# Block-sparse attention: two half buffers for the scores of small units, and block maxima taken one PSUM bank at a time

## The chip, the cores and the metric

The kernel runs on the 8 cores of one Trainium2 chip. The metric is the device time of the slowest core, in microseconds, from start to end of one execution. Each core works on its own 1024 query tokens; no core waits for another inside the kernel.

## The reference, cut to what matters

Four sequences of 2048 tokens pass through one layer: attention, layer norm, a mixture of low-rank experts, layer norm. The part that matters here is the attention, in which each query sees only some of the keys:

```
scores = einsum('bhqd,bhkd->bhqk', q, k) / sqrt(128)
masked = where(k_pos <= q_pos, scores, NEG)
chunk_max = masked.reshape(b, 32, s, s // 16, 16).max(-1)
_, topk_idx = top_k(chunk_max, 8)                 # the 8 best chunks of 16 keys
allowed = causal & (in a top chunk | k_pos < 128 | k_pos > q_pos - 128)
attn = softmax(where(allowed, scores, NEG))
out  = einsum('bhqk,bhkd->bhqd', attn, v) ... @ wo.T
```

There are 32 query heads and 8 key/value heads, of 128 each.

## The kernel before

The kernel runs in stages, with a barrier between them: K and V projections, Q projections, attention, output projection, residual and layer norm, experts, layer norm. In the profiled execution the attention stage lies between about 1720 and 4290 us. The change touches only this stage.

**Units and heads.** The attention runs over 8 units i (128 queries each), and inside a unit over 32 heads h. Unit i sees Nk = 256 (i + 1) keys. The last W = min(384, Nk) of these may need the causal or recent-key rules and are called the border; the first nmid = Nk - W are the middle. So nmid is 0, 128, 384, 640, 896, 1152, 1408 and 1664 in units 0 to 7.

**PSUM.** psS holds the scores of one head: 2048 fp32 columns, 4 banks of 512. ptr0 and ptr1 (one bank each) take the transposes of the probabilities, ptrM the transpose of the mask, and pso the output of P times V.

**One head, in the order of the code.** TensorE: score matmuls into psS, 512 columns each (L367); each waits until its bank is free (bank_free: the exponential or the border add that last read it). Then, for the head before: transposes of Pn into ptr (L318), which ScalarE copies to PT (L324), and P times V into pso (L333). Then VectorE, for the present head: SBc = border scores plus the causal term (L378), chunk maxima of the middle into Cm straight from psS (L387), chunk maxima of the border from SBc (L389), the 8 largest (L393), the negated maximum ngm (L396), the threshold thr (L398), the comparison M01 (L400), a memset for the first 8 chunks (L402), the mask mnegb (L404). Next VectorE copies the output of the head before from pso to ou (L344) and makes the masked border SBf (L413, L416). TensorE transposes mnegb (L423), ScalarE copies it to mnT (L425), and TensorE adds the mask to the middle scores in psS by a matmul with the expansion matrix e16gb (L429). ScalarE takes the exponentials of the middle, one instruction per bank (L440), then of SBf (L447), each with a sum. VectorE adds the sums (zz, L454), takes the reciprocal (L456) and scales into Pn (L458). The transposes of this Pn are issued only after the score matmuls of the next head, so that TensorE's order is: scores of h+1, transposes and P times V of h, mask of h+1.

**Order between instructions.** All waits are written by hand. ST, SV and SS count the finished marked instructions of TensorE, VectorE and ScalarE. Nearly every VectorE instruction waits for VectorE's own last one (`p.w(vec, "SV")`). SBc also waits for the last score matmul of its head (ts). At the end of a unit the last head's transposes and P times V are done with nothing beside them, the output goes to memory by four DMAs on SyncE's queue (L468), and VectorE waits for them (QD, L470) before the next unit. zz waits for ScalarE's sums and for t_pt_last, the count reached by the transposes of the head before.

Of the kernel before, what the change touches and what calls it, by code (L numbers as in the profile page):

```python
# [6 lines left out]
F32 = mybir.dt.float32  # L7
# [49 lines left out]
def build(p: P):  # L57
# [212 lines left out]
    with contextlib.ExitStack() as s2:  # L270
# [20 lines left out]
        with contextlib.ExitStack() as sp:  # L291
            psS = sp.enter_context(nc.psum_tensor("psS", [128, 2048], F32))
            ptr = [sp.enter_context(nc.psum_tensor(f"ptr{j}", [128, 1024], BF16)) for j in range(2)]
            ptrM = sp.enter_context(nc.psum_tensor("ptrM", [128, 128], BF16))
            pso = sp.enter_context(nc.psum_tensor("pso", [128, 128], F32))
            bank_free = [("SV", 0)] * 4
# [3 lines left out]
            pend_o = None  # L300
            sv_oevac = 0
            t_av_prev = 0
            t_pt_last = 0

            def emit_pt_av(st):
# [4 lines left out]
                for g in range(ngr):  # L310
# [15 lines left out]
                    trg[j] = ("SS", ev[g])  # L326
                t_pt_last = p.cnt["ST"]
                for kt in range(ntile):
                    p.w(te, "SS", ev[kt // 8])
                    if kt == 0:  # L330
                        p.w(te, "SV", sv_oevac)
                    vsl = Vtm[:, kt * 1024 + kvh * 128: kt * 1024 + (kvh + 1) * 128]
                    ins = te.matmul(pso[:], vsl, PT[:, kt * 128:(kt + 1) * 128],  # L333
                                    start=(kt == 0), stop=(kt == ntile - 1))
# [4 lines left out]
            def emit_oevac(st):  # L339
                nonlocal sv_oevac  # L340
                (h, t_av) = st
                p.w(vec, "ST", t_av)
                p.w(vec, "SV")
                sv_oevac = p.inc(vec.tensor_copy(ou[:, h * 128:(h + 1) * 128], pso[:]), "SV")  # L344

            for i in range(NUNIT):
# [7 lines left out]
                while off < nmid:  # L354
                    n = min(512, nmid - off)
                    mid_banks.append((off // 512, off, n))
                    off += n
                for h in range(NH):
                    kvh = h // 4
                    qsl = Qfm[:, h * OWN + i * 128: h * OWN + (i + 1) * 128]  # L360
                    off = 0
                    while off < Nk:
                        n = min(512, Nk - off)
                        bank = off // 512
                        gs, gv = bank_free[bank]
                        p.w(te, gs, gv)
                        ins = te.matmul(psS[:, off:off + n], qsl,  # L367
                                        Kfm[:, kvh * S + off: kvh * S + off + n],
                                        start=True, stop=True)
                        off += n  # L370
                    ts = p.inc(ins, "ST")
                    if pend is not None:
                        pend_o = emit_pt_av(pend)
                        pend = None
                    p.w(vec, "ST", ts)
                    cneg = cnegB[:, i * 384: i * 384 + W]
                    p.w(vec, "SV")
                    p.inc(vec.tensor_add(SBc[:, 0:W], psS[:, nmid:Nk], cneg[:, 0:W]), "SV")  # L378
                    sv_sbc = p.cnt["SV"]
                    if nmid % 512 != 0:  # L380
                        bank_free[nmid // 512] = ("SV", sv_sbc)
                    for bank in range((nmid + 511) // 512, (Nk + 511) // 512):
                        bank_free[bank] = ("SV", sv_sbc)
                    if nmid > 0:
                        p.w(vec, "SV")
                        src = psS[:, 0:nmid].rearrange("p (c k) -> p c k", k=16)
                        p.inc(vec.tensor_reduce(Cm[:, 0:ncmid], src, AX.X, ALU.max), "SV")  # L387
                    p.w(vec, "SV")
# [30 lines left out]
                    if nmid > 0:  # L419
                        p.w(te, "SV", sv_mneg)  # L420
                        gs, gv = mnT_g
                        p.w(te, gs, gv)
                        tmt = p.inc(te.transpose(ptrM[:], mnegb[:], identb[:]), "ST")  # L423
                        p.w(sc, "ST", tmt)
                        ssm = p.inc(sc.copy(mnT[:], ptrM[:]), "SS")  # L425
                        mnT_g = ("SS", ssm)
                        p.w(te, "SS", ssm)
                        for (bank, off, n) in mid_banks:
                            ins = te.matmul(psS[:, off:off + n], mnT[:],  # L429
                                            e16gb[:, off:off + n], start=False, stop=True,  # L430
                                            skip_group_check=True)
                        t_mask = p.inc(ins, "ST")
                    else:
                        t_mask = p.cnt["ST"]
# [3 lines left out]
                    for (bank, off, n) in mid_banks:  # L438
                        p.w(sc, "SS")
                        ssv = p.inc(sc.activation(Ebuf[:, off:off + n], psS[:, off:off + n],  # L440
                                                  AF.Exp, bias=ngm[:, 0:1],
                                                  accum_out=zparts[:, zcol:zcol + 1]), "SS")
                        zcol += 1
                        bank_free[bank] = ("SS", ssv)
                    p.w(sc, "SV", sv_sbf)
# [451 lines left out]
```

How the kernel before makes its waits and increments, by code:

```python
    def inc(self, instr, name, k=1):  # L48
        instr.then_inc(self.sems[name], k)
        self.cnt[name] += k
        return self.cnt[name]
# [1 line left out]
    def w(self, eng, name, val=None):  # L53
        eng.wait_ge(self.sems[name], self.cnt[name] if val is None else val)
```

## Time and profile before

| what | value |
|---|---|
| median of the 2 runs shown | 6224.36 us (6219.68 and 6229.03) |
| the profiled execution | 6226.67 us, span 6225.0 us on core 2 |
| spans of the 8 cores | 6155.4 to 6225.0 us |
| mean granted clock of the cores | 0.662 to 0.666 |
| TensorE busy | 3090.0 us (50% of the span) |
| VectorE busy | 2021.8 us (32%) |
| ScalarE busy | 1058.4 us (17%) |
| share of the last chain | VectorE 27%, DMA 22%, TensorE 20%, issue 13%, ScalarE 11% |

The busy shares are means over stages of different kinds: the projections are fed by DMA, and the attention stage moves almost nothing. A time in the profile is in microseconds from the start of the span, and a line number is that of the code above. In the rows, PE is TensorE's matmuls, PEld its weight loads, DVE VectorE, ACT ScalarE. "Issue" in the chain is time in which an engine waited for nothing that the profile shows.

### The profile page before, as it was taken

The numbers are of one execution on the slowest core, as the hardware profiler recorded it, in microseconds if no ns is written. First come the engines' busy times: TensorE is split into PE (matmuls) and PEld (weight loads), VectorE is DVE, ScalarE is ACT, GpSimd is POOL, SyncE is SP. The second block draws the span as 40 slices with busy tenths as digits, with TensorE's granted clock in tenths as the row PEclk, the third lists the DMA queues.
The fourth block names the chain that finished last, engine by engine and source line by source line (L and its number), as shares of the span: only waits on it lengthen the run. The fifth ranks groups of instructions, "written<-read, shape, count | busy, mean of one in ns | idle before, by whom it ended". The sixth has DMA issues, their size and how long they took to land.

```text
span 6225.0 us, 55762 instructions; the slowest of 8 cores (6155.4 to 6225.0 us)
## 1 busy us (share of the span) xinstructions
PE 3090.0 (50%) x14003; PEld 1400.1 (22%) x14240; DVE 2021.8 (32%) x4597; ACT 1058.4 (17%) x2316; POOL 760.4 (12%) x1444
## 2 busy tenths in 40 slices
PE   5657665656512233444455555656777511275300
PEld 1222222222201111222222232333232211132100
DVE  1120002121265555555555454542000133211233
ACT  0000000000012222333333343442000022100011
POOL 2323332323200000000000000001221100121000
PEclk8989988888855555555555555556888855587655
DMA  8879886878700000000000000004777633473333
GB/s 130 128 106 138 130 136 101 125 107 125 109 1 7 7 1 7 1 7 1 7 1 1 8 1 7 1 1 90 166 169 163 144 122 122 118 162 64 83 117 115
DMA packets 408684, 471.04 MB, mean 76 GB/s; under 512 B 168064, under 2 KB 284800, under 8 KB 404032
## 3 DMA queue, kind: packets, MB, share of 16 engines
q0 software_dynamic: 207360, 252.27, 27.9%
q1 hardware_dynamic: 201024, 215.19, 11.1%
q8 instruction: 136, 2.23, 0.1%
q14 instruction: 164, 1.34, 0.1%
HBM read 652.41 MB, written 67.11 MB: 116 GB/s over the span
## 4 chain that ended last, share of the span: by engine, by line
DVE 27%; DMA 22%; PE 20%; issue 13%; ACT 11%; SPq 2%; DVEq 2%; another core or an unknown queue 2%; POOL 1%; ACTq 0%; POOLq 0%; PEldq 0%
DMA wqt<-wqT 6%; ACT Ebuf L440 5%; PE pw L497 5%; DVE Cm L387 4%; PE pq L238 3%; PE pk L160 3%; DMA wot<-woT 3%; DMA wkvt<-wkT 3%; ACT Ebuf L447 3%; PE psS L429 3%; DVE SBc L378 2%; DMA wkvt<-wvT 2%; DVE Cm L389 2%; DVE Pn L458 2%; PE pB L773 2%
## 5 line engine op out<-in xcount | busy, mean ns | idle before, releaser
L160 PE MATMUL pk<-xbt,wkvt 128*128 128x512 bf16 x2006 | 500.7, 396 | 197.5 <-DMA wkvt<-wkT 81.5
L238 PE MATMUL pq<-xot,wqt 128*128 128x512 bf16 x2008 | 505.5, 399 | 186.7 <-DMA wqt<-wqT 141.6
L497 PE MATMUL pw<-oft,wot 128*128 128x512 bf16 x2007 | 474.4, 392 | 173.6 <-DMA oft<-oscr 136.3
L318 PE MATMUL ptr<-identb,Pn 128*128 128x128 bf16 x2304 | 286.3, 307 | 518.7 <-DVE Pn L458 518.7
L488 POOL DMA_DIRECT2D wot<-woT x256 | 135.1, 528 | 3104.3 <-ACTq L97 2605.8
L333 PE MATMUL pso<-PT,Vtm 128*128 128x128 bf16 x2304 | 338.0, 265 | 254.1 <-ACT PT L324 106.4
L367 PE MATMUL psS<-Kfm,Qfm 128*128 128x512 bf16 (+1 forms) x624 | 319.2, 548 | 284.1 <-ACT Ebuf L440 278.3
L324 ACT COPY PT<-ptr 128x1024 bf16<-128x1024 bf16 (+3 forms) x384 | 294.2, 801 | 658.8 <-PE ptr L318 658.8
L318 PEld LDWEIGHTS ptr<-identb,Pn 128*128 128x128 bf16 x2304 | 225.5, 139 | 634.1 <-issue 634.1
L440 ACT ACTIVATE Ebuf<-psS,ngm 128x512 bf16<-128x512 f32 (+2 forms) x512 | 300.6, 587 | 309.2 <-PE psS L429 249.9
L447 ACT ACTIVATE Ebuf<-SBf,ngm 128x384 bf16<-128x384 f32 (+1 forms) x256 | 153.9, 601 | 1004.6 <-DVE SBf L416 983.8
L333 PEld LDWEIGHTS pso<-PT,Vtm 128*128 128x128 bf16 x2304 | 240.1, 104 | 371.5 <-issue 320.9
L238 PEld LDWEIGHTS pq<-xot,wqt 128*128 128x128 bf16 x2048 | 194.1, 101 | 500.2 <-issue 326.7
L160 PEld LDWEIGHTS pk<-xbt,wkvt 128*128 128x128 bf16 x2048 | 192.5, 100 | 504.5 <-issue 328.8
L497 PEld LDWEIGHTS pw<-oft,wot 128*128 128x128 bf16 x2048 | 198.8, 100 | 449.0 <-issue 244.2
L454 DVE TENSOR_REDUCE zz<-zparts 128x1 f32<-128x2 f32 (+4 forms) x256 | 39.9, 156 | 731.0 <-ACT Ebuf L447 455.8
L387 DVE TENSOR_REDUCE Cm<-psS 128x8 f32<-128x128 f32 (+6 forms) x224 | 244.5, 1092 | 23.5 <-DVE SBc L378 0.5
L429 PE MATMUL psS<-e16gb,mnT 128*128 128x128 bf16 (+2 forms) x438 | 174.7, 499 | 140.5 <-ACT mnT L425 140.5
L249 DVE CAST qbst<-pq 128x512 bf16<-128x512 f32 x32 | 22.1, 692 | 672.2 <-PE pq L238 568.8
L505 DVE CAST wst<-pw 128x512 bf16<-128x512 f32 x32 | 22.1, 692 | 613.2 <-PE pw L497 410.2
L230 POOL DMA_DIRECT2D xot<-xoT x256 | 135.4, 529 | 582.1 <-PE pq L238 560.9
L152 POOL DMA_DIRECT2D xbt<-xbT x256 | 135.6, 530 | 539.0 <-PE pk L160 496.9
(115 smaller groups left out, 3292.3 us busy)
## 6 DMA issues: line engine op xcount, KB each, us to landing
xot<-xoT POOLq DMA_DIRECT2D x256, 256.0 KB, 5.5
oft<-oscr SPq DMA_DIRECT2D x256, 256.0 KB, 4.5
xbt<-xbT POOLq DMA_DIRECT2D x256, 128.0 KB, 5.6
wkvt<-wkT POOLq DMA_DIRECT2D x128, 256.0 KB, 7.3
wkvt<-wvT POOLq DMA_DIRECT2D x128, 256.0 KB, 6.9
wqt<-wqT POOLq DMA_DIRECT2D x256, 128.0 KB, 6.7
wot<-woT POOLq DMA_DIRECT2D x256, 128.0 KB, 4.5
x1t<-x1Tscr SPq DMA_DIRECT2D x96, 256.0 KB, 3.9
```

What stands on the lines that cost most here:

```text
L152: p.inc(gp.dma_start(out=xbt[b][:], in_=xbT[ch * 128:(ch + 1) * 128, tt * 512:(tt + 1) * 512]), f"QA{b}", 16)
L160: ins = te.matmul(pk[kb][:], wkvt[b][:, kb * 128:(kb + 1) * 128], xbt[b][:], start=(ch == 0), stop=(ch == 31))
L238: ins = te.matmul(pq[ob * 2 + hf][:], wqt[b][:, ob * 128:(ob + 1) * 128], xot[b][:, hf * 512:(hf + 1) * 512], start=(ch == 0), stop=(ch == ...
L318: ins = te.transpose(ptr[j][:, t * 128:(t + 1) * 128], Pn[:, kt * 128:(kt + 1) * 128], identb[:])
L324: ev[g] = p.inc(sc.copy(PT[:, g * 1024: g * 1024 + nt * 128], ptr[j][:, 0:nt * 128]), "SS")
L333: ins = te.matmul(pso[:], vsl, PT[:, kt * 128:(kt + 1) * 128], start=(kt == 0), stop=(kt == ntile - 1))
L367: ins = te.matmul(psS[:, off:off + n], qsl, Kfm[:, kvh * S + off: kvh * S + off + n], start=True, stop=True)
L387: p.inc(vec.tensor_reduce(Cm[:, 0:ncmid], src, AX.X, ALU.max), "SV")
L429: ins = te.matmul(psS[:, off:off + n], mnT[:], e16gb[:, off:off + n], start=False, stop=True, skip_group_check=True)
L440: ssv = p.inc(sc.activation(Ebuf[:, off:off + n], psS[:, off:off + n], AF.Exp, bias=ngm[:, 0:1], accum_out=zparts[:, zcol:zcol + 1]), "SS")
L447: p.inc(sc.activation(Ebuf[:, nmid:Nk], SBf[:, 0:W], AF.Exp, bias=ngm[:, 0:1], accum_out=zparts[:, zcol:zcol + 1]), "SS")
L497: ins = te.matmul(pw[blk * 2 + hf][:], wot[b][:, blk * 128:(blk + 1) * 128], oft[b][:, hf * 512:(hf + 1) * 512], start=(ch == 0), stop=(ch ...
```

## The change

1. For units with Nk up to 1024 (0 to 3), psS is used as two halves of two banks: even heads write columns from 0, odd heads from 1024 (`base`). All readers and writers of psS add base, and bank_free is kept for the bank really used. For larger units base is 0 and all is as before.
2. Each score matmul raises ST by itself, and ts_sl keeps the count of each.
3. The chunk maxima of the middle are taken with one reduce per bank, each of which waits for the score matmul of its own bank. They now stand ahead of SBc in VectorE's order; before, one reduce over all middle columns stood behind SBc.
4. pso is 256 columns wide, in the same bank. Even heads use the first half and odd heads the second, with a wait for the copy of head h-2 in place of that of h-1.

The diff, without the places that only add base to psS:

```diff
-            pso = sp.enter_context(nc.psum_tensor("pso", [128, 128], F32))
+            pso = sp.enter_context(nc.psum_tensor("pso", [128, 256], F32))
-            sv_oevac = 0
+            sv_oevac = {0: 0, 1: 0}
...
+                hp = h % 2
                 for kt in range(ntile):
                     p.w(te, "SS", ev[kt // 8])
                     if kt == 0:
-                        p.w(te, "SV", sv_oevac)
+                        p.w(te, "SV", sv_oevac[hp])
                     vsl = Vtm[:, kt * 1024 + kvh * 128: kt * 1024 + (kvh + 1) * 128]
-                    ins = te.matmul(pso[:], vsl, PT[:, kt * 128:(kt + 1) * 128],
+                    ins = te.matmul(pso[:, hp * 128:(hp + 1) * 128], vsl, PT[:, kt * 128:(kt + 1) * 128],
...
+                base = 0
                 for h in range(NH):
+                    base = (h % 2) * 1024 if Nk <= 1024 else 0
...
+                    ts_sl = []
                     while off < Nk:
                         n = min(512, Nk - off)
-                        bank = off // 512
+                        bank = (base + off) // 512
                         gs, gv = bank_free[bank]
                         p.w(te, gs, gv)
-                        ins = te.matmul(psS[:, off:off + n], qsl,
+                        ins = te.matmul(psS[:, base + off: base + off + n], qsl,
                                         Kfm[:, kvh * S + off: kvh * S + off + n],
                                         start=True, stop=True)
+                        ts_sl.append(p.inc(ins, "ST"))
                         off += n
-                    ts = p.inc(ins, "ST")
+                    ts = ts_sl[-1]
                     if pend is not None:
                         pend_o = emit_pt_av(pend)
                         pend = None
+                    for (bank, off, n) in mid_banks:
+                        p.w(vec, "ST", ts_sl[off // 512])
+                        p.w(vec, "SV")
+                        src = psS[:, base + off: base + off + n].rearrange("p (c k) -> p c k", k=16)
+                        p.inc(vec.tensor_reduce(Cm[:, off // 16: (off + n) // 16], src,
+                                                AX.X, ALU.max), "SV")
                     p.w(vec, "ST", ts)
                     cneg = cnegB[:, i * 384: i * 384 + W]
                     p.w(vec, "SV")
-                    p.inc(vec.tensor_add(SBc[:, 0:W], psS[:, nmid:Nk], cneg[:, 0:W]), "SV")
+                    p.inc(vec.tensor_add(SBc[:, 0:W], psS[:, base + nmid: base + Nk], cneg[:, 0:W]), "SV")
...
-                    if nmid > 0:
-                        p.w(vec, "SV")
-                        src = psS[:, 0:nmid].rearrange("p (c k) -> p c k", k=16)
-                        p.inc(vec.tensor_reduce(Cm[:, 0:ncmid], src, AX.X, ALU.max), "SV")
```

## Rows read from the trace of the kernel before

**Rows 1.** Busy us by stretch; columns as in the first line.
```profile
core 2: us, PE busy (x) PEld busy (x) DVE busy (x) ACT busy (x) POOL busy (x), PEclk, DMA share, GB/s
2400.00:2600.00 200.00, 83.28 (x409) 40.87 (x416) 106.77 (x313) 64.81 (x162) 0.00 (x0) 0.50 0.02 6
4000.00:4200.00 200.00, 119.73 (x604) 63.16 (x611) 99.53 (x226) 84.95 (x195) 0.00 (x0) 0.50 0.00 1
```

**Rows 2.** Timeline, a head of unit 7: start, duration, instruction, idle before.
```profile
4251.33 0.75 DVE L458 TENSOR_SCALAR Pn<-Ebuf,rz 128x2048 bf16<-128x2048 bf16 x1
4252.19 0.56 DVE L378 TENSOR_TENSOR SBc<-psS,cnegB 128x384 f32<-128x384 f32 x1
...
4252.85 1.89 DVE L387 TENSOR_REDUCE Cm<-psS 128x104 f32<-128x1664 f32 x1
...
4254.75 2.19 PE L333 MATMUL pso<-PT,Vtm 128*128 128x128 bf16 x16 [0.56 <-DVE Cm L387]
...
4257.02 0.23 DVE L404 TENSOR_SCALAR mnegb<-M 128x128 bf16<-128x128 f32 x1
...
4257.50 0.27 PE L423 MATMUL ptrM<-identb,mnegb 128*128 128x128 bf16 x1 [0.55 <-DVE mnegb L404]
...
4258.26 1.55 PE L429 MATMUL psS<-e16gb,mnT 128*128 128x512 bf16 x4 [0.50 <-ACT mnT L425]
...
4262.68 1.14 PE L367 MATMUL psS<-Kfm,Qfm 128*128 128x512 bf16 x2 [0.28 <-ACT Ebuf L440]
...
4263.70 0.19 ACT L447 ACTIVATION_READ_ACCUMULATOR Ebuf<-SBf,ngm 128x1 f32 x1
4264.12 0.16 DVE L454 TENSOR_REDUCE zz<-zparts 128x1 f32<-128x5 f32 x1 [5.16 <-ACT Ebuf L447]
...
4265.51 0.56 DVE L378 TENSOR_TENSOR SBc<-psS,cnegB 128x384 f32<-128x384 f32 x1
```

**Rows 3.** Timeline, a head of unit 2.
```profile
2200.21 0.27 PE L423 MATMUL ptrM<-identb,mnegb 128*128 128x128 bf16 x1 [1.10 <-DVE mnegb L404]
...
2200.98 0.48 PE L429 MATMUL psS<-e16gb,mnT 128*128 128x384 bf16 x1 [0.50 <-ACT mnT L425]
...
2202.48 0.80 PE L367 MATMUL psS<-Kfm,Qfm 128*128 128x512 bf16 x2 [1.02 <-ACT Ebuf L440]
2202.95 0.19 ACT L447 ACTIVATION_READ_ACCUMULATOR Ebuf<-SBf,ngm 128x1 f32 x1
2203.38 0.15 DVE L454 TENSOR_REDUCE zz<-zparts 128x1 f32<-128x2 f32 x1 [1.70 <-PE psS L367]
```

**Rows 4.** Groups by shape, VectorE, attention stage: busy us, mean ns; idle before.
```profile
L378 DVE TENSOR_TENSOR SBc<-psS,cnegB 128x384 f32<-128x384 f32 x224 | 124.9, 558 | 68.9 <-DMA oscr<-ou 45.9 <-DVE Pn L458 0.5
L389 DVE TENSOR_REDUCE Cm<-SBc 128x24 f32<-128x384 f32 x224 | 123.8, 553 | 23.9 <-DVE Cm L387 1.1
...
L387 DVE TENSOR_REDUCE Cm<-psS 128x104 f32<-128x1664 f32 x32 | 60.5, 1892 | 3.3
...
L387 DVE TENSOR_REDUCE Cm<-psS 128x40 f32<-128x640 f32 x32 | 26.4, 825 | 3.3
...
L387 DVE TENSOR_REDUCE Cm<-psS 128x8 f32<-128x128 f32 x32 | 9.3, 292 | 3.3
```

**Rows 5.** VectorE's waits, attention stage: us in total, times, longest.
```profile
DVE zz L454 <- ACT Ebuf L447: 455.8, 164, 5.6
DVE zz L454 <- PE psS L367: 275.2, 92, 4.7
DVE SBc L378 <- DMA oscr<-ou: 45.9, 7, 6.6
DVE ou L344 <- PE pso L333: 29.4, 22, 4.8
```

**Rows 6.** Timeline, a head of unit 0.
```profile
1730.58 0.19 ACT L447 ACTIVATION_READ_ACCUMULATOR Ebuf<-SBf,ngm 128x1 f32 x1
...
1731.01 0.15 DVE L454 TENSOR_REDUCE zz<-zparts 128x1 f32<-128x1 f32 x1 [0.99 <-ACT Ebuf L447]
```

**Rows 7.** The chain in order of time, a head of unit 3: start, length, what.
```profile
2617.64 0.02 DVEq L54
```

More of the change, by code:

```diff
@@ L339, in emit_oevac @@
             def emit_oevac(st):
-                nonlocal sv_oevac
                 (h, t_av) = st
+                hp = h % 2
                 p.w(vec, "ST", t_av)
                 p.w(vec, "SV")
-                sv_oevac = p.inc(vec.tensor_copy(ou[:, h * 128:(h + 1) * 128], pso[:]), "SV")
+                sv_oevac[hp] = p.inc(vec.tensor_copy(ou[:, h * 128:(h + 1) * 128],
+                                                     pso[:, hp * 128:(hp + 1) * 128]), "SV")
             for i in range(NUNIT):
@@ L377, in build @@
                     p.w(vec, "SV")
-                    p.inc(vec.tensor_add(SBc[:, 0:W], psS[:, nmid:Nk], cneg[:, 0:W]), "SV")
+                    p.inc(vec.tensor_add(SBc[:, 0:W], psS[:, base + nmid: base + Nk], cneg[:, 0:W]), "SV")
                     sv_sbc = p.cnt["SV"]
                     if nmid % 512 != 0:
-                        bank_free[nmid // 512] = ("SV", sv_sbc)
-                    for bank in range((nmid + 511) // 512, (Nk + 511) // 512):
+                        bank_free[(base + nmid) // 512] = ("SV", sv_sbc)
+                    for bank in range((base + nmid + 511) // 512, (base + Nk + 511) // 512):
                         bank_free[bank] = ("SV", sv_sbc)
-                    if nmid > 0:
-                        p.w(vec, "SV")
-                        src = psS[:, 0:nmid].rearrange("p (c k) -> p c k", k=16)
-                        p.inc(vec.tensor_reduce(Cm[:, 0:ncmid], src, AX.X, ALU.max), "SV")
                     p.w(vec, "SV")
@@ L428, in build @@
                         for (bank, off, n) in mid_banks:
-                            ins = te.matmul(psS[:, off:off + n], mnT[:],
+                            ins = te.matmul(psS[:, base + off: base + off + n], mnT[:],
                                             e16gb[:, off:off + n], start=False, stop=True,
@@ L439, in build @@
                         p.w(sc, "SS")
-                        ssv = p.inc(sc.activation(Ebuf[:, off:off + n], psS[:, off:off + n],
+                        ssv = p.inc(sc.activation(Ebuf[:, off:off + n], psS[:, base + off: base + off + n],
                                                   AF.Exp, bias=ngm[:, 0:1],
@@ L443, in build @@
                         zcol += 1
-                        bank_free[bank] = ("SS", ssv)
+                        bank_free[(base + off) // 512] = ("SS", ssv)
                     p.w(sc, "SV", sv_sbf)
```

## The prediction

> **What bounds the kernel now.** I first read the busy times over stretches of the attention stage [rows 1]. No engine is full there: between 2400 and 2600 us TensorE is busy 83 of 200 us and VectorE 107, and near the end of the stage 120 and 100. So a chain of dependences sets the time, not one engine's throughput, and the timeline of a single head has to show which one.
>
> The timeline of a head of unit 7 [rows 2] shows it. Pn of one head starts at 4251.33. VectorE then goes on to the next head without a pause: SBc at 4252.19, the block reduce L387 at 4252.85 for 1.89 us, and so on to mnegb, which ends at 4257.02 + 0.23 = 4257.25. TensorE transposes mnegb (4257.50) and adds the mask to the scores (4258.26, 1.55 us). ScalarE takes the exponentials, and its last record starts at 4263.70 and ends at 4263.89. VectorE picks up with zz at 4264.12, then Pn, and the next SBc starts at 4265.51. The head therefore lasts 4265.51 - 4252.19 = 13.32 us, and everything in it follows on what came before. The whole stretch from Pn to mnegb is VectorE work back to back. Anything added there is paid in full; anything taken off TensorE's side work is paid only if it was late.
>
> Two pieces of TensorE work lie beside this chain. The score matmuls of the next head (L367) wait for the exponentials that free their banks. The last two start at 4262.68 and take 1.14 us, so they end at 4263.82, and the first VectorE instruction that reads them starts at 4265.51: they are 1.69 us early [rows 2]. The P*V matmuls run from 4254.75 to 4256.94, while VectorE first asks for their result behind mnegb, at 4257.25: 0.31 us early.
>
> **Part 1: two halves of psS for Nk up to 1024 (units 0 to 3).** The scores of head h+1 no longer wait for the exponentials of head h, so they move forward to just behind the mask matmul. In unit 2 [rows 3] the mask matmul ends at 2200.98 + 0.48 = 2201.46 and the score matmuls start at 2202.48; they could start about 1.0 us earlier. Now they end at 2202.48 + 0.80 = 2203.28, and they are read for the first time behind Pn, which itself lies behind zz (2203.38). The matmul is early already, and making it earlier moves nothing. On ScalarE and TensorE nothing is added: the same matmuls are issued in the same order, and what stands behind them in TensorE's queue (the transposes of Pn) waits for Pn anyway. Cost and gain 0. If that cover were gone, the cost would be the length of the score matmuls, 0.80 us a head in unit 2.
>
> **Part 2: two halves of pso.** The P*V matmuls of head h wait for the copy of head h-1 now, and would wait for that of h-2. But they also need Pn of head h, and the copy of h-1 stands ahead of Pn of h in VectorE's own queue. The wait is met before it is reached, in every head. Cost and gain 0.
>
> **Part 3: the block maxima bank by bank, ahead of SBc.** Before, one L387 reduces all nmid columns. After, there is one reduce per 512 columns. The duration by size is exact in the rows [rows 4]: 128 columns take 292 ns, 640 take 825, 1664 take 1892. That is (1892 - 292) / 1536 = 1.042 ns a column and 292 - 133 = 159 ns for an instruction whatever its size. The columns stay the same, so each extra reduce costs 159 ns plus the pause before an instruction. For the pause: L389 sits idle 23.9 us over 224 instructions, or 0.107 us, and L387 3.3 us over 32, or 0.103. With the latter, 0.262 us for each extra reduce.
>
> The number of extra reduces follows from nmid = Nk - W in the code: 0, 128, 384, 640, 896, 1152, 1408, 1664 for units 0 to 7, so 0, 1, 1, 2, 2, 3, 3, 4 reduces, and 0, 0, 0, 1, 1, 2, 2, 3 more than now. That is 9 for one head of each unit, times 32 heads, 288 in all. 288 x 0.262 = 75.5 us. All of it lies in the VectorE stretch that [rows 2] shows without a pause, so it is all on the path.
>
> The Trainium skill (VectorE: DVE Perf Modes, the section on the TRN2 errata) says much the same in general: an instruction pays a fixed cost between tiles, and many small tiles pay it each time. Its table gives 120 cycles at 0.96 GHz for a PSUM source, an estimate of 125 ns where the rows show 159; by the table the sum would be 288 x (0.125 + 0.103) = 66 us, by the rows 75.5. The rows decide.
>
> **Part 4: the moved order and the new waits.** SBc now comes behind the block reduces, directly ahead of the reduce that reads it. VectorE already runs such pairs with the ordinary pause (L378, L387 and L389 all show 0.10 us), so the order is free. Each block reduce waits for TensorE's semaphore as well as for VectorE's own: 16 slices for one head of each unit, times 32, are 512 new waits on values that were reached long before. In the trace SBc already has both waits; without the seven DMA waits it sat idle (68.9 - 45.9) / 217 = 0.106 us, no more than L389 with one wait, 0.107 [rows 4, 5]. So a met wait costs 0. Behind the waiting reduce stands all VectorE work of the head, so an unmet one would be paid; [rows 2] shows the scores 1.69 us early. What could be gained is that the first reduce starts before the last score matmul ends. Only the first head of a unit could use that, and there VectorE waits 45.9 / 7 = 6.6 us for the output DMA [rows 5], which the diff leaves. Gain 0. TensorE's extra increments per score matmul are off the path and cost 0.
>
> A small gain bounds the sum from below: VectorE waited 29.4 us in 22 cases for the P*V matmuls [rows 5], some of them at the ends of units, where nothing changes. With mnegb later by 0.26 us or more from unit 3 on, the short ones among the rest may vanish; I take 5 us as the most and 0 as the value.
>
> **The sum.** The profiled execution took 6226.7 us (span 6225.0, slowest core 2), 2.3 us above the median of the runs. 6226.7 + 75.5 = 6302.2, so 6302 us, 1.2% more. Heads of units 3 to 7 become longer by 0.26, 0.26, 0.52, 0.52 and 0.79 us; units 0 to 2 stay.
>
> **Rivals.**
> *Waits with a price of their own (ends over 2% slower).* If a met semaphore wait ahead of a VectorE instruction cost about as much as the pause itself, 0.10 us, the 512 new ones would add 51 us: 6302 + 51 = 6353, 2.0% more. It decides from (124.5 - 75.5) / 512 = 0.096 us a wait. Against it are the equal pauses with one wait and two. Chance 0.05.
>
> *The scores were on the path.* The list of waits puts 275.2 us in 92 cases of zz's waiting down to the score matmuls [rows 5]. Were that real, unit 2 (the only double-buffered unit with that label in the stretches I read) would gain up to 1.0 us a head, 32 us, and the time would be 6302 - 32 = 6270. Against it: zz carries no wait for those matmuls in the code, and it starts the same 0.24 us behind ScalarE's last record in unit 2 (2202.95 + 0.19 = 3.14, then 3.38) as in unit 0 (1730.58 + 0.19, then 1731.01), where no score matmul is near [rows 3, 6]. The label is a matter of which event came last. Chance 0.05.
>
> *TensorE's clock rises.* The mask and score matmuls of units 1 to 3 become one burst. If that brought the granted clock from 0.50 (1.2 GHz) to the upper level, the mask transpose and mask matmul on the path would halve. Taking unit 2's 0.48 us for the mask matmul and 0.27 us for the transpose [rows 3] as the mean of the three units, that is 0.375 x 96 = 36 us: 6266. Against it: with unit 7's burst (a 1.55 us mask matmul, transposes and P*V nearly back to back), TensorE busy 120 of 200 us, the clock is still 0.50 [rows 1, 2]. Chance 0.03. The Trainium skill (TensorE: Matmul & The Clock Gate, Part 1) says that sustained activity opens the gate; by that rule denser bursts are the right direction, and the trace shows that much denser ones than these don't do it here.
>
> *The reduce hides its fixed part.* If instructions on separate banks overlapped, the extra reduces would cost only the pause: 288 x 0.103 = 30 us, 6256. Each waits for the one before by VectorE's semaphore, so I see no way to it. Chance 0.02.
>
> **How the numbers follow.** Forecast 0.85, the rivals 0.05, 0.05, 0.03 and 0.02 as above. A real gain of over 2% needs 124.5 us off the path, and no case gives it. Within the forecast, the unknown costs reach from 75.5 - 5 to 75.5 + 10 (512 waits at the 0.02 us that the chain gives a step of VectorE's own queue [rows 7]), and the two runs of before lie 9 us apart, on a program of which over half is DMA-fed stages; that gives about 6286 to 6324 as its own range. The rivals on both sides hold 0.15, so this range suffices. Two per cent is about what a measurement of this kernel can tell from no change: over 2% faster 0.01, within 2% 0.93, over 2% slower 0.06.
>
> **What would show it right or wrong.** In the changed profile L387's successor should have forms of 512, 384 and 128 columns only, the first near 159 + 533 = 692 ns, 512 instructions in all, with pauses of 0.10 us. A head of unit 7 should last 14.1 us, and one of unit 3 0.26 us longer than now, with units 1 and 2 unchanged. In units 1 to 3 the score matmuls should start right behind the mask matmul while zz stays 0.24 us behind ScalarE. The granted clock should stay 0.50. The forecast falls if the pauses ahead of the new reduces are longer than 0.10 us, if a first reduce stands waiting for its score matmul, or if heads of units 1 and 2 change in length.

## The result, and the profile after

The changed kernel takes 6287 us in the median against 6228 us for the kernel before. The ratio is 1.0104, with a 95% interval from 1.0078 to 1.0131, which is 49 to 82 us more. The forecast was +75.5 us, and 6302 us for the time. The change made the kernel slower, by less than the 2% that the prediction took as the limit of no change, but clear of the noise. The profiled execution took 6297.9 us, 71.2 us more than the one of before.

The attention stage itself can be read more closely than the whole. In the tables below, "stage" is the time from the first to the last of the 256 zz instructions, read from the timeline: 2552.4 us before and 2630.2 us after, or +77.8 us. "A head" is the median distance of two zz in a unit. It was 8.03, 9.27 and 13.33 us in units 2, 3 and 7 before, and is 8.03, 9.53 and 14.12 us after. The other stages took a few us less in this pair of executions; over the twelve profiles of this study what lies outside the stage differs by far more, from 3653 to 3749 us.

First the timeline of a head of unit 7 of the changed kernel (start us, duration us, instruction, and in brackets the idle time before it), which answers to [rows 2]:

```profile
4325.82 0.75 DVE L466 TENSOR_SCALAR Pn<-Ebuf,rz 128x2048 bf16<-128x2048 bf16 x1
4326.68 2.68 DVE L385 TENSOR_REDUCE Cm<-psS 128x32 f32<-128x512 f32 x4
...
4329.25 2.19 PE L334 MATMUL pso<-PT,Vtm 128*128 128x128 bf16 x16 [0.56 <-ACT PT L324]
4329.46 0.56 DVE L390 TENSOR_TENSOR SBc<-psS,cnegB 128x384 f32<-128x384 f32 x1
...
4332.30 0.23 DVE L412 TENSOR_SCALAR mnegb<-M 128x128 bf16<-128x128 f32 x1
...
4337.96 1.14 PE L372 MATMUL psS<-Kfm,Qfm 128*128 128x512 bf16 x2 [0.28 <-ACT Ebuf L448]
...
4338.98 0.19 ACT L455 ACTIVATION_READ_ACCUMULATOR Ebuf<-SBf,ngm 128x1 f32 x1
4339.40 0.16 DVE L462 TENSOR_REDUCE zz<-zparts 128x1 f32<-128x5 f32 x1 [4.81 <-ACT Ebuf L455]
```

The four reduces of one head follow Pn with the ordinary pause of 0.11 us and take 2.68 us together, where one took 1.89. From the end of Pn (4326.57) to the end of mnegb (4332.53) it is 5.96 us now. It was 4257.25 - 4252.08 = 5.17 us in [rows 2]. The difference, 0.79 us, is the whole change of the head. Nothing behind mnegb is different: the score matmuls still end (4339.10) just ahead of zz (4339.40). The idle time of zz is 4.81 us here and 5.16 in [rows 2] because the instruction that makes SBf (L424) happened to pause for 0.46 us in this head; zz starts no later for it.

The groups by shape on VectorE in the attention stage (busy us and mean ns of one, then the idle time before them), answering to [rows 4]:

```profile
L385 DVE TENSOR_REDUCE Cm<-psS 128x32 f32<-128x512 f32 x288 | 199.3, 692 | 63.0 <-DMA oscr<-ou 32.8 <-DVE Pn L466 0.9 <-DVE Cm L385 0.5
...
L390 DVE TENSOR_TENSOR SBc<-psS,cnegB 128x384 f32<-128x384 f32 x224 | 125.0, 558 | 23.8 <-PE ptr L318 0.5 <-DVE Cm L385 0.2
...
L385 DVE TENSOR_REDUCE Cm<-psS 128x24 f32<-128x384 f32 x96 | 53.6, 558 | 16.3 <-DMA oscr<-ou 6.6
...
L385 DVE TENSOR_REDUCE Cm<-psS 128x8 f32<-128x128 f32 x128 | 37.4, 292 | 20.4 <-DMA oscr<-ou 6.6 <-DVE Cm L385 0.9
```

The single group of these reduces in the profile before, on its page:

```profile
L387 DVE TENSOR_REDUCE Cm<-psS 128x8 f32<-128x128 f32 (+6 forms) x224 | 244.5, 1092 | 23.5 <-DVE SBc L378 0.5
```

These rows hold almost the whole account. The reduces are 288 + 96 + 128 = 512 and take 290.3 us, where 224 took 244.5. So 45.8 us went into the fixed part of 288 more instructions, 159 ns each. Their idle time is 63.0 + 16.3 + 20.4 = 99.7 us, of which 46.0 is the wait for the output DMA that SBc had before; with SBc's 23.8 that leaves 77.5 us. Before, SBc's 23.0 and L387's 23.5 made 46.5. So the pauses grew by 31.0 us. Together 76.8 of the stage's 77.8 us.

The waits of the attention stage, answering to [rows 5] (us in total, times, longest):

```profile
DVE zz L462 <- ACT Ebuf L455: 509.9, 195, 5.6
DVE zz L462 <- PE psS L372: 223.1, 61, 4.7
DVE Cm L385 <- DMA oscr<-ou: 45.9, 7, 6.6
DVE ou L345 <- PE pso L334: 26.2, 8, 4.8
```

The label "zz waits for the score matmuls" fell from 92 cases to 61, yet zz's waits make 733.0 us in all where they made 731.0. In unit 2 the scores did come earlier:

```profile
2232.10 0.48 PE L437 MATMUL psS<-e16gb,mnT 128*128 128x384 bf16 x1 [0.50 <-ACT mnT L433]
2232.24 0.56 DVE L424 SCALAR_TENSOR_TENSOR SBf<-SBc,tqb 128x384 f32<-128x384 f32 x1
2232.37 0.84 PE L372 MATMUL psS<-Kfm,Qfm 128*128 128x512 bf16 x2
...
2234.07 0.19 ACT L455 ACTIVATION_READ_ACCUMULATOR Ebuf<-SBf,ngm 128x1 f32 x1
2234.49 0.15 DVE L462 TENSOR_REDUCE zz<-zparts 128x1 f32<-128x2 f32 x1 [1.69 <-ACT Ebuf L455]
```

This timeline of a head of unit 2 answers to [rows 3]. The score matmuls follow the mask matmul at once and end at 2233.21, 1.28 us ahead of zz. They were 0.10 us ahead before. zz still starts 0.23 us behind ScalarE's last record, and the head still lasts 8.03 us.

### The profile page after: what moved, and what is told of

Same layout as the page of the kernel before. It is cut to its first block, busy times and chain, and to the rows that moved or that the text cites. A ratio compares the mean times of both kernels' runs of the same rounds, so it can differ in the third digit from the quotient of the medians.

```text
span 6296.1 us, 56850 instructions; the slowest of 8 cores (6248.5 to 6296.1 us)
## 1 busy us (share of the span) xinstructions
PE 3069.7 (49%) x14003; PEld 1399.6 (22%) x14240; DVE 2067.4 (33%) x4885; ACT 1058.3 (17%) x2316; POOL 760.0 (12%) x1444
## 3 DMA queue, kind: packets, MB, share of 16 engines
q1 hardware_dynamic: 201024, 215.19, 11.1%
## 4 chain that ended last, share of the span: by engine, by line
DVE 27%; DMA 22%; PE 21%; issue 13%; ACT 11%; SPq 2%; DVEq 2%; another core or an unknown queue 1%; POOL 1%; ACTq 0%; POOLq 0%; PEldq 0%
DMA wqt<-wqT 6%; PE pw L505 5%; ACT Ebuf L448 5%; DVE Cm L385 4%; PE pq L238 3%; PE pk L160 3%; ACT Ebuf L455 3%; DMA wkvt<-wkT 3%; PE psS L437 3%; DMA wot<-woT 3%; DVE SBc L390 2%; DVE Cm L397 2%; DMA wkvt<-wvT 2%; DVE Pn L466 2%; PE pB L781 2%
## 5 line engine op out<-in xcount | busy, mean ns | idle before, releaser
L160 PE MATMUL pk<-xbt,wkvt 128*128 128x512 bf16 x2006 | 497.8, 393 | 196.5 <-DMA wkvt<-wvT 77.5
L385 DVE TENSOR_REDUCE Cm<-psS 128x32 f32<-128x512 f32 (+2 forms) x512 | 290.2, 567 | 99.7 <-DMA oscr<-ou 45.9
L462 DVE TENSOR_REDUCE zz<-zparts 128x1 f32<-128x2 f32 (+4 forms) x256 | 39.9, 156 | 733.0 <-ACT Ebuf L455 509.9
```

The lines of the kernel that those rows point to most:

```text
L160: ins = te.matmul(pk[kb][:], wkvt[b][:, kb * 128:(kb + 1) * 128], xbt[b][:], start=(ch == 0), stop=(ch == 31))
L385: p.inc(vec.tensor_reduce(Cm[:, off // 16: (off + n) // 16], src, AX.X, ALU.max), "SV")
```

## The experiments

The experiments were made in four groups (e1 to e4, e5 to e7, e8 and e9, e10), each on one chip with its own runs of the kernel before. The ratio is to those, with its interval. The last four columns come from the timeline of each profile, on its slowest core, and are compared across chips; e7 and e9, the same kernel on two chips, differ by 2 us in the stage.

| kernel | ratio | stage us | a head of unit 2 | unit 3 | unit 7 |
|---|---|---|---|---|---|
| before | 1 | 2552.4 | 8.03 | 9.27 | 13.33 |
| changed | 1.0104 (1.0078 to 1.0131) | 2630.2 | 8.03 | 9.53 | 14.12 |
| e1 split only | 1.0122 (1.0054 to 1.0190) | 2630.9 | 8.04 | 9.53 | 14.12 |
| e2 halves only | 0.9980 (0.9949 to 1.0010) | 2552.8 | 8.04 | 9.27 | 13.33 |
| e3 met waits | 1.0029 (0.9994 to 1.0065) | 2560.8 | 8.03 | 9.27 | 13.33 |
| e4 pieces of 256 | 1.0332 (1.0271 to 1.0393) | 2733.4 | 8.30 | 9.79 | 14.90 |
| e5 signal per mask matmul | 0.9883 (0.9843 to 0.9924) | 2455.4 | 7.98 | 9.11 | 12.32 |
| e6 early maxima | 0.9986 (0.9954 to 1.0017) | 2540.5 | 8.03 | 9.42 | 13.31 |
| e7 early maxima, new order | 0.9431 (0.9370 to 0.9492) | 2182.3 | 6.72 | 7.56 | 10.82 |
| e9 e7 again | 0.9358 (0.9308 to 0.9408) | 2180.5 | 6.72 | 7.56 | 10.82 |
| e8 e7 without halves | 0.9533 (0.9474 to 0.9592) | 2280.0 | 7.85 | 8.69 | 10.83 |
| e10 e7 with one reduce | 0.9582 (0.9498 to 0.9665) | 2313.6 | 6.72 | 7.72 | 12.48 |

**e1: the split alone.** My theory: the extra reduces are the whole loss. The rival: it comes from the new order, the halves or the signals. The edit, on the kernel before:

```diff
-                    if nmid > 0:
+                    for (bank, off, n) in mid_banks:
+                        p.w(vec, "ST", ts)
                         p.w(vec, "SV")
-                        src = psS[:, 0:nmid].rearrange("p (c k) -> p c k", k=16)
-                        p.inc(vec.tensor_reduce(Cm[:, 0:ncmid], src, AX.X, ALU.max), "SV")
+                        src = psS[:, off:off + n].rearrange("p (c k) -> p c k", k=16)
+                        p.inc(vec.tensor_reduce(Cm[:, off // 16: (off + n) // 16], src, AX.X, ALU.max), "SV")
```

> The kernel before with one edit: the middle block maxima are taken with one reduce per bank, still behind SBc, each with its own two waits. No halves of psS or pso, no signal per score matmul. My theory (the split is the whole loss): 288 extra reduces at 0.262 us, +75 us on the attention stage, ratio about 1.012, the same as the changed kernel within 0.3%; a head of unit 7 lasts 14.1 us. Rival (the loss comes from the new order, the halves or the signals): ratio 1.000 to 1.004.

The stage is 2630.9 us, 0.7 us from the changed kernel, and the heads agree to 0.01 us. The split explains all of it, and the new order of the reduces and SBc, which e1 leaves out, is worth nothing.

**e2: everything but the split.** The edit, on the changed kernel, the second part standing behind SBc:

```diff
-                    for (bank, off, n) in mid_banks:
-                        p.w(vec, "ST", ts_sl[off // 512])
-                        p.w(vec, "SV")
-                        src = psS[:, base + off: base + off + n].rearrange("p (c k) -> p c k", k=16)
...
+                    if nmid > 0:
+                        p.w(vec, "SV")
+                        src = psS[:, base:base + nmid].rearrange("p (c k) -> p c k", k=16)
+                        p.inc(vec.tensor_reduce(Cm[:, 0:ncmid], src, AX.X, ALU.max), "SV")
```

> The changed kernel with the middle maxima as before: one reduce over all middle columns, behind SBc. The halves of psS and pso and the signal per score matmul stay. My theory: all of these are off the path, ratio 1.000 (0.997 to 1.003), heads of units 1 and 2 as before at 7.24 and 8.03 us. Rival (the scores were on the path): units 1 to 3 shorten by up to 1.0 us a head, ratio 0.985 to 0.995. Rival (TensorE's clock rises by the denser burst): granted clock above 0.50 in units 1 to 3.

The stage is 2552.8 us, 0.4 us from the kernel before. The halves, the second half of pso and the signals together are worth nothing in either direction. This also settles the label. In the groups by shape, this is zz with two parts (units 1 and 2), first in the kernel before and then in e2:

```profile
L454 DVE TENSOR_REDUCE zz<-zparts 128x1 f32<-128x2 f32 x64 | 9.9, 155 | 95.7 <-PE psS L367 53.4 <-ACT Ebuf L447 42.4
...
L460 DVE TENSOR_REDUCE zz<-zparts 128x1 f32<-128x2 f32 x64 | 9.9, 155 | 95.6 <-ACT Ebuf L453 95.6
```

Of the 95.7 us of idle time before, 53.4 were put down to the score matmuls. With those a microsecond earlier the idle time is the same and the label is gone.

**e3: the price of a met wait.**

```diff
                     if nmid > 0:
+                        for _ in range(8):
+                            p.w(vec, "ST", ts)
                         p.w(vec, "SV")
```

> The kernel before with 8 more waits of VectorE on the score matmuls' count ahead of each middle reduce, all met long before: 1792 waits over units 1 to 7, 3.5 times the number that the change adds. My theory: a met wait costs nothing, or at most the 0.02 us of a queue step: 0 to +36 us, ratio 1.000 to 1.006. Rival (a wait has a price near the pause, 0.10 us): +179 us, ratio 1.029.

The stage grew by 8.4 us for 1792 waits, 0.005 us each. The median heads did not change at all. The growth sits in few places, as these rows of e3 show (idle time before the middle reduce, by shape; it was 3.3 in both before):

```profile
L389 DVE TENSOR_REDUCE Cm<-psS 128x72 f32<-128x1152 f32 x32 | 43.4, 1358 | 5.1 <-DVE SBc L378 2.3
...
L389 DVE TENSOR_REDUCE Cm<-psS 128x24 f32<-128x384 f32 x32 | 17.8, 558 | 3.3
```

Of the 224 middle reduces 21 stood idle for 0.4 to 0.5 us behind an instruction long done, where one did before; the others show the ordinary pause. Such pauses of VectorE (0.3 to 0.6 us, zz left out) occur in every kernel here on a few instructions of the stage: 39 before, 46 in the changed kernel, 60 in e3, 50 in e4. What makes them was not tried. Scaled to the change's 512 waits, e3's growth gives an estimate of 2.4 us. The rival needed 0.096 us a wait.

**e4: twice as fine.** On the changed kernel:

```diff
-                    for (bank, off, n) in mid_banks:
+                    for off in range(0, nmid, 256):
+                        n = min(256, nmid - off)
```

> The changed kernel with the middle reduced in pieces of 256 columns: 28 reduces for one head of each unit in place of 16, and 7 before the change. My theory (0.262 us for each reduce beyond the first): 672 extra reduces against the kernel before, +176 us, ratio 1.028; a head of unit 7 lasts 13.33 + 6 x 0.262 = 14.90 us; a piece of 256 columns takes 425 ns. Rival (something other than the count of reduces, as the order or the halves, makes the loss): about the changed kernel's 1.010.

Stage +181.0 us against the kernel before, where +176 was expected. A head of unit 7 lasts 14.90 us, to the hundredth what 13.33 + 6 x 0.262 gives, and one of unit 2 takes 8.30, its one extra reduce. The groups by shape of e4:

```profile
L386 DVE TENSOR_REDUCE Cm<-psS 128x16 f32<-128x256 f32 x672 | 285.4, 425 | 111.0 <-DMA oscr<-ou 39.5 <-PE ptr L318 1.4 <-DVE Pn L467 1.4
...
L386 DVE TENSOR_REDUCE Cm<-psS 128x8 f32<-128x128 f32 x224 | 65.3, 292 | 30.0 <-DMA oscr<-ou 6.6 <-DVE Cm L386 0.5
```

The loss goes with the count of reduces.

**e5: a signal per slice where the stall is.** The change let the readers of the scores start on the first slice, although the scores were never late. The mask matmuls are on the path, and the exponentials wait for the last of them. The edit, on the kernel before:

```diff
                                             skip_group_check=True)
-                        t_mask = p.inc(ins, "ST")
-                    else:
-                        t_mask = p.cnt["ST"]
+                            t_mask.append(p.inc(ins, "ST"))
                     zcol = 0
-                    p.w(sc, "ST", t_mask)
                     p.w(sc, "SV", sv_mneg)
                     for (bank, off, n) in mid_banks:
+                        p.w(sc, "ST", t_mask[bank])
```

> The kernel before with one edit on the path in place of beside it: each mask matmul raises TensorE's count, and the exponential of a bank waits for its own mask matmul and not for the last one. Same instructions otherwise. My theory (a signal per slice pays only where the wait for the last slice ends the stall): units 3 to 7 gain the time from the first mask matmul's end to the last one's, about 0.11, 0.32, 0.53, 0.75 and 0.96 us a head, 85 us in all, ratio 0.986; a head of unit 7 lasts 12.4 us. Rival (signals per slice bring nothing anywhere in this chain, as for the scores): 1.000.

Stage -97 us, ratio 0.9883. The timeline of unit 7, first the first exponential in the kernel before (the head of [rows 2]), then e5:

```profile
4260.02 0.69 ACT L440 ACTIVATE Ebuf<-psS,ngm 128x512 bf16<-128x512 f32 x1 [1.90 <-PE psS L429]
...
4105.75 1.55 PE L430 MATMUL psS<-e16gb,mnT 128*128 128x512 bf16 x4 [0.50 <-ACT mnT L426]
4105.90 0.56 DVE L416 SCALAR_TENSOR_TENSOR SBf<-SBc,tqb 128x384 f32<-128x384 f32 x1
4106.49 0.69 ACT L439 ACTIVATE Ebuf<-psS,ngm 128x512 bf16<-128x512 f32 x1 [0.88 <-DVE SBf L416]
```

In e5 the first exponential starts 0.74 us behind the first mask matmul's start, while others still run. Before, the mask matmuls took as long, and the exponential started 1.76 us behind the first one's start (4258.26), when all four had ended. The head fell by 1.01 us, where 0.96 was expected. Units 1 and 2 gained 0.05 us each, where I expected nothing. The same 0.05 us lies in every unit: units 3 to 7 gained 0.16, 0.37, 0.59, 0.80 and 1.01 us against 0.11, 0.32, 0.53, 0.75 and 0.96, and over 224 heads it makes the 12 us by which the stage fell more than the 85 us of the expectation. The edit also moved ScalarE's wait for the mask matmul behind its wait for mnegb, so that one met wait fewer stands behind the one that ends last. Whether this is the reason was not tried.

**e6: the maxima where VectorE waits.** VectorE idles 5.16 us ahead of zz in unit 7 [rows 2]. Here the work of head h+1 goes there. On the changed kernel, with its blocks put into functions (the diff is cut to the calls, and its remarks are added here):

```diff
                     ss_exp = p.cnt["SS"]
+                    if h + 1 < NH:
+                        nxt = emit_qk(h + 1)      # score matmuls of the next head
+                        emit_mid(*nxt)            # its reduces, one per bank
+                        if dbl:                   # Nk <= 1024
+                            emit_border(*nxt)     # SBc and the border maxima
                     p.w(vec, "SS", ss_exp)
```

> The changed kernel with one move: the score matmuls and middle maxima of head h+1 (for units 0 to 3 also SBc and the border maxima) stand ahead of zz of head h in VectorE's order, where it waits for the exponentials. Same instructions, same duration. Theory A (with VectorE's stretch shortened, P times V ahead of the mask transpose in TensorE's order becomes the bound): a head of unit 7 lasts 13.0 us, as P times V ends 4.87 us behind Pn and mnegb now ends 5.96 us behind it; units 2 and 3 gain under 0.5 us; ratio to before 0.99 to 1.005. Theory B (VectorE's stretch is the only bound): unit 7 falls by the whole of its early reduces, 2.8 us, to 11.3 us, and the ratio is about 0.955.

Theory A holds in kind: the ratio is 0.9986 and unit 7 lasts 13.31 us, not 11.3. The 13.0 that I gave it was 0.3 us too short. The timeline of e6 shows the bound:

```profile
4209.45 2.21 PE L334 MATMUL pso<-PT,Vtm 128*128 128x128 bf16 x16 [0.56 <-DVE M L419]
...
4209.73 0.23 DVE L423 TENSOR_SCALAR mnegb<-M 128x128 bf16<-128x128 f32 x1
4211.63 0.26 PE L442 MATMUL ptrM<-identb,mnegb 128*128 128x128 bf16 x1
4211.84 0.29 DVE L345 CAST ou<-pso 128x128 bf16<-128x128 f32 x1 [1.89 <-PE pso L334]
```

mnegb is there at 4209.96, but its transpose stands behind P times V in TensorE's order and starts at 4211.63. VectorE stands behind the same matmuls for 1.89 us. Over the stage (waits of VectorE in e6):

```profile
DVE ou L345 <- PE pso L334: 376.2, 242, 4.8
DVE Cm L381 <- PE psS L371: 291.9, 283, 3.1
```

The first row had 29.4 us in 22 cases before. The stall went from VectorE's own work to P times V. What I had missed lies at zz, which starts about 0.5 us later than ScalarE allows, behind the last reduces.

**e7 and e9: the same with TensorE's order changed.** P times V of the head before is issued behind the present head's mask matmuls, in units 4 to 7 in pieces between the next head's score matmuls. Its copy comes a head later, behind mnegb, and P times V waits for the newest copy of either half of pso. e5's signals are in, and the last reduce of 128 columns stays behind Pn in units 5 and 7. The diff is cut to the main lines, with remarks added:

```diff
-                    if pend is not None:
-                        pend_o = emit_pt_av(pend)
+                    pv = (pend, emit_pt(pend))            # transposes and copies only
...
+                    if dbl or h + 1 == NH:                # behind the mask matmuls
+                        nxt = emit_qk(h + 1)
+                        pend_o = emit_av(*pv)             # P times V
...
+                        if not dbl:                       # behind the exponentials
+                            nxt = emit_qk(h + 1, pv)      # scores and P times V in turns
```

> The early maxima of e6, a signal per mask matmul as in e5, and TensorE's order changed: P times V of the head before now stands behind the mask matmuls of the present head, in units 4 to 7 in pieces between the score matmuls of the next head; its copy to ou comes one head later. The last middle reduce of 128 columns stays behind Pn in units 5 and 7. Same instructions otherwise. Theory A (e6 was limited by P times V): heads of units 0 to 7 last about 5.0, 6.1, 6.5, 7.3, 8.7, 9.6, 10.0 and 11.1 us, 416 us less than before in all, ratio 0.933. Theory B (something else limits, as the score matmuls coming too late for the early reduces in units 4 to 7): only units 0 to 3 gain, some 180 us, ratio 0.97.

> The kernel of e7 once more beside e8, on the same chip. Expected: attention stage 2182 us within 10 us, ratio to before 0.937 to 0.949, granted clock in unit 7 again near 0.7 and not 0.50.

The stage is 370 us shorter than before, against 416 expected, and the ratios are 0.9431 and 0.9358. The second lies just below the range I had given, while the two stages agree to 2 us. It is the fastest kernel of this study, about 6% faster than the kernel before and 7% faster than the changed one. Units 0 to 3 last 5.05, 6.16, 6.72 and 7.56 us, each up to 0.3 us more than expected; unit 4 lasts 9.11 for 8.7, and unit 7 10.82 for 11.1. The granted clock in unit 7 is 0.68 in e7 and 0.67 in e9, as was expected for e9. The timeline of e7, unit 7:

```profile
3825.29 0.59 PE L384 MATMUL psS<-Kfm,Qfm 128*128 128x512 bf16 x1
3825.67 0.63 PE L342 MATMUL pso<-PT,Vtm 128*128 128x128 bf16 x4
...
3826.05 0.69 DVE L399 TENSOR_REDUCE Cm<-psS 128x32 f32<-128x512 f32 x1 [1.72 <-PE psS L384]
...
3826.92 0.69 DVE L399 TENSOR_REDUCE Cm<-psS 128x32 f32<-128x512 f32 x1 [0.18 <-PE psS L384]
...
3827.79 0.69 DVE L399 TENSOR_REDUCE Cm<-psS 128x32 f32<-128x512 f32 x1 [0.18 <-PE psS L384]
...
3828.05 0.19 ACT L491 ACTIVATION_READ_ACCUMULATOR Ebuf<-SBf,ngm 128x1 f32 x1
3828.15 0.39 PE L342 MATMUL pso<-PT,Vtm 128*128 128x128 bf16 x4
3828.58 0.16 DVE L506 TENSOR_REDUCE zz<-zparts 128x1 f32<-128x5 f32 x1
```

Three reduces run while ScalarE takes the exponentials, each as soon as its own score matmul is done, and zz starts at 3828.58, 0.34 us behind ScalarE's last record (it ends at 3828.24). In the medians of unit 7 the head is 2.50 us shorter than in the kernel before: 1.60 us in VectorE's stretch from Pn to mnegb, and 1.01 us from the first mask matmul to the first exponential, which is e5's gain, less 0.11 us ahead of zz.

**e8: are the halves worth something now?** The edit, on e7:

```diff
-                    base = (h % 2) * 1024 if dbl else 0
+                    base = 0
...
                     if dbl or h + 1 == NH:                # behind the mask matmuls
-                        nxt = emit_qk(h + 1)
                         pend_o = emit_av(*pv)
...
+                        if dbl:                           # behind the exponentials
+                            nxt = emit_qk(h + 1)
```

> e7 with the halves of psS taken away: all scores start at column 0, and in units 0 to 3 the score matmuls of head h+1 are issued behind the exponentials of head h, whose banks they need; all else as in e7. Theory A (the halves pay once the maxima stand in the time in which VectorE waits for the exponentials): the first early reduce starts about 0.6, 0.8 and 0.75 us later in units 1, 2 and 3, and the heads last 6.8, 7.5 and 8.3 us in place of 6.16, 6.72 and 7.56; the attention stage grows from 2182 to about 2250 us, ratio to before about 0.953. Theory B (the halves are worth nothing in this order too): as e7, 2182 us and 0.943.

The halves are worth 98 to 100 us in this order, 2280.0 against 2182.3 and 2180.5, and nothing in the order of the changed kernel (e2). I had priced them at about 70. The timeline of e8, unit 3, shows the missing part:

```profile
2486.82 0.69 ACT L482 ACTIVATE Ebuf<-psS,ngm 128x512 bf16<-128x512 f32 x1 [0.88 <-DVE SBf L456]
...
2487.74 1.14 PE L384 MATMUL psS<-Kfm,Qfm 128*128 128x512 bf16 x2
...
2488.50 0.69 DVE L399 TENSOR_REDUCE Cm<-psS 128x32 f32<-128x512 f32 x1 [1.72 <-PE psS L384]
```

The score matmuls wait for the exponential and for the record that reads its sum, start at 2487.74, and free the first reduce 0.76 us later. VectorE waits 1.72 us there, and 0.59 us in e7: 1.13 us a head, where I had taken 0.75. Units 4 to 7 last the same as in e7 to 0.01 us, so the loss lies in units 1 to 3 alone.

**e10: is the split worth something now?** e7 with one reduce over all middle columns, which waits for the last score matmul that it reads, and with none left behind Pn.

```diff
-                    for (bank, off, n) in which:
-                        p.w(vec, "ST", ts_sl[off // 512])
+                    for (bank, off, n) in ([(0, 0, nmid)] if which else []):
+                        p.w(vec, "ST", ts_sl[(nmid - 1) // 512])
```

> e7 with the split taken away: one reduce over all middle columns, which waits for the last score matmul that it reads, and stands ahead of zz as the early reduces of e7 do. Nine reduces fewer for one head of each unit. Theory A (in this order one reduce per bank pays, because the first banks are reduced while the last scores are still being made): heads of units 3 to 7 become longer than in e7 by about 0.15, 0.5, 0.9, 1.1 and 1.55 us, the attention stage grows from 2181 to about 2316 us, ratio to before 0.958. Theory B (the split only costs, here too): the stage shrinks by up to 288 x 0.262 = 75 us, to about 2110 us, ratio 0.928.

The stage is 2313.6 us, where 2316 was expected. The ratio is 0.9582, and unit 7 takes 12.48 us in place of 10.82. The timeline of e10, unit 7:

```profile
3905.96 0.38 PE L384 MATMUL psS<-Kfm,Qfm 128*128 128x512 bf16 x1
3906.52 1.89 DVE L399 TENSOR_REDUCE Cm<-psS 128x104 f32<-128x1664 f32 x1 [3.95 <-PE psS L384]
3908.51 0.16 DVE L506 TENSOR_REDUCE zz<-zparts 128x1 f32<-128x5 f32 x1
```

VectorE waits 3.95 us for the last score matmul, and only then starts 1.89 us of work that zz has to wait for. The same split that costs 78 us in the changed kernel gains 131 to 133 us here, with its 159 ns and its pause still paid for each extra reduce. TensorE's clock accounts for little of this: in unit 7 it was 0.62 in e10 and 0.67 to 0.68 in e7 and e9, and those heads of e10 in which it was above 0.70 last 12.1 us in place of 12.48. All 32 at that length would take some 7 us off e10 (an estimate).

## Why the prediction was right, point by point

- **The chain.** VectorE's stretch from Pn to mnegb was named as the place in which everything added is paid in full. It grew by 0.79 us in unit 7, and the head by 0.79 us.
- **The split.** 288 reduces at 0.262 us: the duration of 512 columns came out at 692 ns, as forecast, and the fixed part at 159 ns. e1 showed the split to be the whole, and e4 that it goes by the count. The stage grew by 77.8 us for 75.5 forecast; the pauses grew by 31.0 us where 288 x 0.103 gives 29.7, which leaves 1 to 2 us to the rare longer pauses (46 in place of 39; by e3 an estimate of 2.4 us). The estimate from the Trainium skill's 120 cycles for a PSUM source (VectorE: DVE Perf Modes, the section on the TRN2 errata) was 66 us for the stage, and the 159 ns measured for each further reduce decide for the rows.
- **The halves, at nothing.** The scores came to lie 1.28 us ahead of zz in unit 2 and nothing moved; e2 puts the halves of psS and pso and the signals together at 0.4 us, and e1 the moved order at nothing. The rival by the waits' label is refuted by the same runs.
- **The new waits, at nothing.** 0.005 us each by e3, a twentieth of what the rival needed.
- **P times V.** The bound of 5 us was enough: the waits put down to it fell from 29.4 us in 22 cases to 26.2 in 8.
- **TensorE's clock.** It stayed at 0.50 in the changed kernel's attention stage, as forecast, so that rival is out for this change. But the reason given for it, that a larger busy share had not raised the clock before, does not hold in general. In e9 the clock rose next to heads at 0.50 that were less busy than e5's, which stayed at 0.50. And the rival priced the rise by mask matmuls of half the length, while in e7 the upper level fell on the transposes of Pn and left those, all but a few, at their old length (last section).
- **The whole.** The ratio's interval, 49 to 82 us, holds the forecast and the stage's 77.8 us too, so the 65 us in its middle show no gain elsewhere. The time itself was placed less well than the difference: the median of 6287 us lies at the lower edge of the range of 6286 to 6324, and the terms that the prediction names for this range (70.5 to 85.5 us more than 6226.7, and 9 us between two runs) give 6288 to 6321. That the profiled execution came out 4 us from 6302 is in part luck, since its other stages happened to take 6.6 us less.

## What to carry to other kernels

A buffer more, or a signal per slice, pays only where the reader stands waiting. Ask first what the reader is doing when the data arrives: in unit 7 it was another 1.7 us of its own work away. Cutting an instruction into slices costs its fixed part and a pause each time, here 0.26 us together; it pays it back only if the first slices then fill a time in which the engine waits. The two parts of this change were worth 98 and 131 us once the reader's work stood ahead of its wait and the next bound, P times V in TensorE's order, was moved as well.

## What the runs showed of the hardware that was not expected

The granted clock of TensorE rose within the attention stage of e7, e9, e8 and e10, though not in the first half of it: units 0 to 4 stayed at 0.50, and the mean was 0.58 to 0.68 in units 5 to 7. In all the other kernels it is 0.50 in every unit. Busy us by stretch, three in e9, then one in e5 (columns as in [rows 1], other cores):

```profile
2600.00:2800.00 200.00, 102.67 (x573) 59.89 (x572) 125.51 (x352) 81.63 (x198) 0.00 (x0) 0.50 0.00 1
3000.00:3200.00 200.00, 103.85 (x630) 61.03 (x631) 123.14 (x338) 91.13 (x222) 0.00 (x0) 0.60 0.00 1
3600.00:3800.00 200.00, 117.70 (x764) 69.70 (x762) 131.77 (x332) 103.75 (x238) 0.00 (x0) 0.68 0.00 1
...
4000.00:4200.00 200.00, 130.58 (x664) 68.70 (x665) 107.66 (x242) 91.16 (x208) 0.00 (x0) 0.50 0.00 1
```

A clock of 0.60 or 0.68 is a mixture of the two levels of 1.2 and 2.4 GHz. Busy times at different clocks can't be set against each other, since the same matmuls take less time at the upper level. Two neighbouring stretches of e9 in unit 5 allow a fair comparison. Each reaches from zz to zz over three heads:

```profile
2929.41:2958.68 29.27, 14.65 (x95) 8.34 (x93) 18.76 (x52) 13.47 (x33) 0.00 (x0) 0.67 0.00 1
2958.68:2987.93 29.25, 16.67 (x96) 9.91 (x94) 18.75 (x51) 13.47 (x33) 0.00 (x0) 0.50 0.00 1
```

In the heads at 0.50 TensorE is busy 57% of the time, and their neighbours with the same work run at 0.67. e5 is busy 65% of its stretch and never leaves 0.50. So the busy share does not tell which kernel gets the upper level. The four kernels in which the clock rose share TensorE's new order, in which P times V stands behind the mask matmuls, in turns with the score matmuls. That this is the cause was not tried by itself.

The two stretches also show what the clock was worth: the three heads last 29.27 us at 0.67 and 29.25 us at 0.50. The work that got faster is not what the head waits for. The 16 transposes of Pn in unit 7 take 1.87 us in the changed kernel's timeline. In e7 they follow the turns of P times V and score matmuls and take 1.05 us, at a granted clock of 1.0. When the mask matmuls of the same head follow, which are on the path, it is back at 0.50, and the four take 1.55 us as before:

```profile
3819.30 1.05 PE L318 MATMUL ptr<-identb,Pn 128*128 128x128 bf16 x16 [1.30 <-DVE Pn L510]
...
3823.63 1.55 PE L470 MATMUL psS<-e16gb,mnT 128*128 128x512 bf16 x4 [0.50 <-ACT mnT L466]
```

It is worth something mainly where the upper level reached the mask's transpose too: of the seven heads of unit 7 in e7 and the six in e9 with a mean clock of 0.84, most are 0.1 to 0.25 us shorter than 10.82; in e9's unit 6 some are shorter by 0.06 us. Summed over the stage this gives an estimate of 1 to 2 of the 370 us.
